# Two recurrence steps projected by one identity product, and the order of early transposes, prefix sums and register loads

**Trace summary.** The page is one execution under the profiler, slowest core; times in us unless marked ns, Lnnn a source line. Parts: engine busy times, 40 slices in busy tenths (PEclk is TensorE's granted clock), DMA queues, the critical chain, the costliest instruction groups (busy, mean ns, idle before and its releaser), DMA issues.

```text
span 399.9 us, 9502 instructions
## 1 busy us (share of the span) xinstructions
PE 371.8 (93%) x2596; PEld 270.2 (68%) x2597; DVE 220.8 (55%) x469; ACT 245.1 (61%) x507; POOL 105.1 (26%) x107
## 2 busy tenths in 40 slices
PE   5979999995999989879999999999999999999991
PEld 4759999963676655646776666766667766667770
DVE  0189999966697989995433343333333333333310
ACT  3766876687376756536666566666666666666630
POOL 1000000000078778300013323332223333223332
PEclk9997999998899999999999999999999999999996
DMA  7999999304477989969789787877777877777982
GB/s 194 432 424 433 428 378 289 108 2 113 76 178 188 222 181 230 173 166 181 164 146 148 134 158 140 155 141 151 134 146 142 156 146 140 142 143 140 142 147 31
DMA packets 137437, 73.38 MB, mean 183 GB/s; under 512 B 115008, under 2 KB 134464, under 8 KB 136256
## 3 DMA queue, kind: packets, MB, share of 16 engines
q1 hardware_dynamic: 130544, 63.94, 65.3%
q0 software_dynamic: 6864, 9.08, 12.8%
HBM read 28.76 MB, written 16.46 MB: 113 GB/s over the span
## 4 chain that ended last, share of the span: by engine, by line
PE 74%; DVE 12%; issue 5%; DMA 3%; ACT 2%; SPq 1%; another core or an unknown queue 1%; POOL 1%; POOLq 0%; DVEq 0%; ACTq 0%
PE z L996 27%; PE py L1084 26%; PE z L1008 9%; PE z L981 4%; PE z L948 3%; PE px L1093 2%; DVE w_slots L517 2%; DVE w_slots L516 2%; DVE recurrence_w L580 2%; DVE space L580 2%; PE px L988 1%; DMA out<-space 1%; PE py L948 1%; DVE space L594 1%; PE z L961 1%
## 5 line engine op out<-in xcount | busy, mean ns | idle before, releaser
L1084 PE MATMUL py<-w_slots,space 128*128 (+1 forms) x1272 | 150.4, 276 | 7.9 <-DMA space<-recurrence_w 4.3
L1084 PEld LDWEIGHTS py<-w_slots,space 128*128 128x128 f16 x1272 | 124.8, 99 | 26.8 <-DVE space L594 5.1
L996 PE MATMUL z<-w_slots,x_hi 128*128 (+1 forms) x424 | 126.2, 379 | 1.4 <-issue 1.2
L850 ACT ACTIVATE space<-z,tile_scales 128x512 f32<-128x512 f32 x106 | 72.5, 684 | 56.2 <-PE z L996 36.4
L442 POOL DMA_INDIRECT out<-space x37 | 57.5, 1554 | 173.7 <-issue 106.0
L996 PE MATMUL z<-w_slots,x_lo 128*128 (+1 forms) x212 | 80.3, 379 | 0.0
L580 DVE SCALAR_TENSOR_TENSOR recurrence_w<-space,tile_scales,recurrence_w 128x512 f16<-128x512 f32 x54 | 40.4, 750 | 64.5 <-ACT recurrence_w L855 35.4
L580 DVE SCALAR_TENSOR_TENSOR space<-space,tile_scales 128x512 f16<-128x512 f32 x52 | 39.0, 750 | 61.6 <-ACT space L855 53.3
L996 PEld LDWEIGHTS z<-w_slots,x_hi 128*128 128x128 f16 x424 | 41.5, 98 | 42.5 <-issue 3.5
L517 DVE SCALAR_TENSOR_TENSOR w_slots<-w_slots,w_scale 128x1024 f16<-128x1024 f32 x36 | 46.2, 1285 | 1.3
L855 ACT ACTIVATE recurrence_w<-space,tile_scales 128x512 f16<-128x512 f32 x54 | 39.0, 723 | 9.6 <-ACT space L850 3.3
(11 more groups left out here) (114 smaller groups left out, 268.0 us busy)
## 6 DMA issues: line engine op xcount, KB each, us to landing
w_slots<-weights SPq DMA_DIRECT2D x9, 2048.0 KB, 30.3
sorted_rows<-pad_row SPq DMA_DIRECT2D x1, 5031.0 KB, 62.0
space<-sorted_rows SPq DMA_DIRECT2D x39, 129.0 KB, 2.4
space<-x_rows SPq DMA_DIRECT2D x16, 128.0 KB
out<-space SPq DMA_DIRECT2D x16, 128.0 KB
space<-x_cols SPq DMA_DIRECT2D x1, 1024.0 KB, 8.3
space<-recurrence_w SPq DMA_TRANSPOSE x54
space<-space SPq DMA_TRANSPOSE x52
```

The lines of the kernel that those rows point to most:

```text
L850: nc.scalar.activation(hidden[:, half], Z[p][h][:], ACT.Silu, scale=tile_scale(g, 0)).then_inc(hidden_ok, 1)
L996: last = nc.tensor.matmul(Z[p][h][:], x[:, p, k], weight(f, k * HID + h * BANK, BANK, part), start=k == 0 and x is x_hi and part == 0, sto ...
L1084: last = nc.tensor.matmul(PY[p][:, 0:D], hiddenT[:, p, low, q], weight(f, MATRIX + q * D, D, part), start=q == 0 and not low and part == 0 ...
```

**Starting point.**

| what | value |
|---|---|
| median of three runs | 397.96 us (396.52 to 399.16) |
| profiled execution, its own time | 401.65 us |
| profiled execution, its span | 399.9 us |
| TensorE busy | 371.8 us, 93% |
| ScalarE busy | 245.1 us, 61% |
| VectorE busy | 220.8 us, 55% |
| GpSimd busy | 105.1 us, 26% |
| chain that ended last | PE 74%, DVE 12%, issue 5%, DMA 3%, ACT 2% |
| mean granted TensorE clock | 0.975 of full speed |

**Computes.**

```python
xp = jnp.einsum('ntd,dh->nth', x, Wx) + b
def step(prev_h, xp_t):
    next_h = jnp.tanh(xp_t + prev_h @ Wh)
    return (next_h, next_h)
...
shared = silu(x_flat @ shared_w1.T) @ shared_w2.T     # hidden 1024
gate_logits = x_flat @ gate_w.T                       # 8 experts
top_k_gates, top_k_idx = jax.lax.top_k(gate_logits, 2)
top_k_gates = softmax(top_k_gates)
...
selected = sum of the two chosen experts, each weighted by its gate
x = x + shared + selected                             # x is 2 x 1024 x 256, f32
```

**Patch.** The projection of two steps comes by one identity product of 256 columns per half of the features. A pair of steps uses one pair of banks, each step half of a bank's columns, and the next pair of steps the other banks. The product for the first feature half of the next pair stands behind the first step, that for the second half behind the second step. In the second step the wait for the second tanh stands one product earlier. The loops over pairs run over two pairs, and ScalarE's second half of a round is written out. On SyncE the wait for three tiles and the two residual loads move behind the transposes of tile 0. On TensorE the prefix sums move between the high and the low part of the first down product. On GpSimd the register load and the waits for earlier additions move ahead of the wait for the sum to be added.

```diff
@@ -291,15 +291,11 @@
                          pad_row[:].unsqueeze(1).broadcast_to([P, SLOT_TILES, ROW])).then_inc(padded, 16)
             sp.dma_start(out[NTOK:NTOK + P, :], pad_row[:, 0:D]).then_inc(padded_out, 16)
 
-            sp.wait_ge(up_mm, 3 * HALVES)
             x_tiles = x_rows.rearrange("(t p) d -> t p d", p=P)
             out_tiles = out.rearrange("(t p) d -> t p d", p=P)
 
             def tile_of(dram, t):
                 return dram[bass.ds(t, 1), :, :].rearrange("a p d -> (a p) d")
-
-            for g in range(2):
-                sp.dma_start(x_res[:, g], x_tiles[g]).then_inc(x_res_in[g], 16)
 
             def store(g):
                 u = g % RING
@@ -329,6 +325,10 @@
 
             for g in range(TILES):
                 turn(g, g % 2)
+                if g == 0:
+                    sp.wait_ge(up_mm, 3 * HALVES)
+                    for n in range(2):
+                        sp.dma_start(x_res[:, n], x_tiles[n]).then_inc(x_res_in[n], 16)
                 if g > AHEAD:
                     store(g - AHEAD - 1)
                 if g == TILES - 3:
@@ -431,14 +431,14 @@
 
                 u = t % RING
                 waited(idx_ok, t + 1)
-                waited(y_ok, t + (TILES + 1))
-                if t >= 2:
-                    waited(added[(t - 2) % RING], outs_of(t + 2))
                 if 1 <= t <= RING:
                     waited(added[(t - 1) % RING], outs_of(t + 3))
                 elif t:
-                    waited(added[(t - 1) % RING], pool.value_load(neighbour_out[0:1, t:t + 1], min_val=16,
-                                                                  max_val=outs_of(SLOT_TILES + RING)))
+                    neighbour = pool.value_load(neighbour_out[0:1, t:t + 1], min_val=16, max_val=outs_of(SLOT_TILES + RING))
+                    waited(added[(t - 1) % RING], neighbour)
+                if t >= 2:
+                    waited(added[(t - 2) % RING], outs_of(t + 2))
+                waited(y_ok, t + (TILES + 1))
                 nc.gpsimd.indirect_dma_start(
                     out=out, out_offset=bass.IndirectOffsetOnAxis(token_idx[:, u:u + 1], 0),
                     in_=ys[:, u], in_offset=None, compute_op=ALU.add).then_inc(added[u], 16)
@@ -790,12 +790,12 @@
                 act.sem_inc(act_waited, 1)
                 nc.scalar.copy(states[:, :, 0, B:COLS], ends[:, :, 0:COLS - B]).then_inc(start_ok, 1)
 
-            def step_pair(z, h, r, i, find_at=None, starts_next=False):
+            def step_pair(z, h, r, i, p, find_at=None, starts_next=False):
 
                 for u in range(2):
                     for m in range(K):
                         act.wait_ge(z[m], i * 2 + (r * L + u + 1))
-                        nc.scalar.activation(column(m, i * 2 + u + 1), Z[u][m][:, 0:COLS], ACT.Tanh).then_inc(h[m], 1)
+                        nc.scalar.activation(column(m, i * 2 + u + 1), Z[p][m][:, u * COLS:(u + 1) * COLS], ACT.Tanh).then_inc(h[m], 1)
                     if starts_next and u == 1:
                         next_start(r + 1, states[:, :, L])
                     if find_at is not None:
@@ -809,17 +809,20 @@
             next_start(1, guess[:, L % 2])
             for r in range(1, SPECULATIVE_ROUNDS):
                 find_at = (FOUND_BY_DVE - 2) * CHUNKS + r * L
-                for half in range(2):
-                    act.wait_ge(w_in[find_at // CHUNKS + half], 16)
-                    with act.Fori(half * L // 4, (half + 1) * L // 4 - half) as i:
-                        step_pair(z_mm, h_ok, r, i, find_at)
+                act.wait_ge(w_in[find_at // CHUNKS], 16)
+                with act.Fori(0, L // 8) as j:
+                    for p in range(2):
+                        step_pair(z_mm, h_ok, r, j * 2 + p, p, find_at)
+                act.wait_ge(w_in[find_at // CHUNKS + 1], 16)
+                for i in range(L // 4, L // 2 - 1):
+                    step_pair(z_mm, h_ok, r, i, i % 2, find_at)
                 if r < SPECULATIVE_ROUNDS - 1:
-                    step_pair(z_mm, h_ok, r, L // 2 - 1, find_at, starts_next=True)
+                    step_pair(z_mm, h_ok, r, L // 2 - 1, 1, find_at, starts_next=True)
             for k in range(K):
                 act.wait_ge(h_ok[k], r * L + 2)
             for g in range(2):
                 shared_rows(g, g, x_hi_ok)
-            step_pair(z_mm, h_ok, r, L // 2 - 1, find_at)
+            step_pair(z_mm, h_ok, r, L // 2 - 1, 1, find_at)
             act.wait_ge(w_in[LAST], 16)
             act.wait_ge(bound_ok, 1)
             for c in range(WIDES // 2):
@@ -829,8 +832,9 @@
             same = act.value_load(same_count_u[0:1, 0:1], min_val=0, max_val=EXPECTED_SAME)
             with act.If(same != EXPECTED_SAME):
                 with act.Fori(0, GENERAL_ROUNDS) as r:
-                    with act.Fori(0, L // 2) as i:
-                        step_pair(z_mm_general, h_ok_general, r, i)
+                    with act.Fori(0, L // 4) as j:
+                        for p in range(2):
+                            step_pair(z_mm_general, h_ok_general, r, j * 2 + p, p)
                 for k in range(K):
                     act.wait_ge(h_ok_general[k], GENERAL_ROUNDS * L)
                 for g in range(2):
@@ -976,10 +980,13 @@
             pe.wait_ge(h0_in, 16)
             pe.wait_ge(xproj_ok, K * BLOCKS)
 
-            def inject(p, j):
+            def inject(p, i, m):
+                nc.tensor.matmul(Z[p][m][:, 0:BLOCK], identity[:], xproj[:, m, bass.ds(i * BLOCK, BLOCK)],
+                                 start=True, stop=True)
+
+            def inject_first():
                 for m in range(K):
-                    nc.tensor.matmul(Z[p][m][:, 0:COLS], identity[:], xproj[:, m, bass.ds(j * COLS, COLS)],
-                                     start=True, stop=False)
+                    inject(0, 0, m)
 
             def router(start, end):
 
@@ -998,38 +1005,43 @@
                                                 stop=k == K - 1 and x is x_lo)
                 last.then_inc(done, 1)
 
-            def pair(z, h, r, i, first, final, route=False):
+            def pair(z, h, r, i, p, first=False, final=False, route=False):
 
                 for u in range(2):
                     for k in range(K):
-                        if not (first and u == 0):
-                            pe.wait_ge(h[k], i * 2 + (r * L + u))
+                        if k == 0 and not (first and u == 0):
+                            pe.wait_ge(h[0], i * 2 + (r * L + u))
                         for m in range(K):
-                            last = nc.tensor.matmul(Z[u][m][:, 0:COLS], wh_sb[:, k, m * P:(m + 1) * P],
-                                                    column(k, i * 2 + u), start=False, stop=k == K - 1)
+                            if k + m == 1 and not (first and u == 0) and (m == 1) == (u == 1):
+                                pe.wait_ge(h[1], i * 2 + (r * L + u))
+                            last = nc.tensor.matmul(Z[p][m][:, u * COLS:(u + 1) * COLS], wh_sb[:, k, m * P:(m + 1) * P],
+                                                    column(k, i * 2 + u), start=False, stop=k == K - 1, skip_group_check=True)
                             if k == K - 1:
                                 last.then_inc(z[m], 1)
-                    if not (final and u == 1):
-                        inject(1 - u, i * 2 + u + 1)
+                    if not final:
+                        inject(1 - p, i + 1, u)
                     if route and i * 2 + u:
                         router(i * 2 + u - 1, i * 2 + u)
 
             def round_(z, h, r):
-                pair(z, h, r, 0, True, False)
-                with pe.Fori(1, L // 2 - 1) as i:
-                    pair(z, h, r, i, False, False)
-                pair(z, h, r, L // 2 - 1, False, True)
+                for i in range(2):
+                    pair(z, h, r, i, i, first=i == 0)
+                with pe.Fori(1, L // 4 - 1) as j:
+                    for p in range(2):
+                        pair(z, h, r, j * 2 + p, p)
+                for i in range(L // 2 - 2, L // 2):
+                    pair(z, h, r, i, i % 2, final=i == L // 2 - 1)
 
             for r in range(1, SPECULATIVE_ROUNDS - 1):
-                inject(0, 0)
+                inject_first()
                 pe.wait_ge(start_ok, r)
                 round_(z_mm, h_ok, r)
 
             pe.wait_ge(gate_in, 16)
-            inject(0, 0)
+            inject_first()
             pe.wait_ge(start_ok, SPECULATIVE_ROUNDS - 1)
             for i in range(L // 2):
-                pair(z_mm, h_ok, SPECULATIVE_ROUNDS - 1, i, i == 0, i == L // 2 - 1, route=True)
+                pair(z_mm, h_ok, SPECULATIVE_ROUNDS - 1, i, i % 2, first=i == 0, final=i == L // 2 - 1, route=True)
 
 
             for k in range(K):
@@ -1074,10 +1086,19 @@
                 for h in range(HALVES):
                     up_half(p, f, h, up_mm)
 
+            def prefix_sums():
+                pe.wait_ge(picked_ok, 1)
```

(13 more changed lines are left out.)

**Forecast.** Behind the recurrence, VectorE's splitting and TensorE were taken to bound the kernel almost alike. Recurrence 1, the stage behind it 5.5 and tail 0.5 sum to 7 us, from 397.96 to 391; range 387 to 395.

**After the run.** The kernel now needs 1.7% less time.

| kernel | median us | lowest to highest | runs |
|---|---|---|---|
| before | 398.37 | 396.52 to 399.17 | 6 |
| with the change | 391.42 | 390.58 to 392.07 | 6 |

The ratio is 0.983, with a 95% interval of 0.980 to 0.986: 6.8 us less, or 6.95 by the medians. The profiled executions differ by more, 399.9 against 390.1 us of span, because the one of before was slower than its kernel's median (401.65 against 398.37) while the one after lies at it (391.78 against 391.42). So the traces show where time went, and how much it was is read from the times.

What follows compares the result with a forecast made beforehand.

Steps and rivals of the forecast that it cites:

- The stage behind the recurrence: Right behind the recurrence: earlier transposes and sums end TensorE's and VectorE's waits; some 6 us earlier, 5.5 kept.
- The fear that weight splits and row sorting would absorb the lead: Shared stage: stays tied to weight splits and GpSimd's row sorting, shared banks add tanh waits; time 396, within 1% 0.11.
- The prefix sums, counted in the same term: First down product: counts summed after its first 16 passes, near 96; VectorE's gates done near 97 and no wait.
- The recurrence, forecast at about 1 us: Exact rounds: 32 wide projection passes replace 64, saving 0 to 1.0 us a round; net about 1 us for both.
- booked that as a cost: Last pair of recurrence steps: no projection between its two steps to cover tanh, counted against the gain; no separate size.
- the forecast's own counter-case: Strongest way to the other side: weight splits and row sorting absorb the head start; time 396, within 1% 0.11.
- The tail, forecast at 0.5 us: Final additions: the register load leaves the path from an addition's input to its issue; 0.5 us less.
- the other half of the reasoning: Tail: the last issue at 393.42 still waits for the landing of the addition before; limits the tail's 0.5 us.

**Why the prediction was right, and where its steps missed.**

The forecast was 391 us, and 391.42 was measured. The main cause is that the DMA transposes of tile 0 no longer stand behind the residual loads and their wait for three finished tiles on SyncE. With them moved, and the prefix sums brought into the first down product, the kernel lost 6.2 us (3.9 to 8.5) while recurrence and additions stayed as they were; the whole change lost 6.8. With the transposes alone put back late in the changed kernel, only 2.0 us of the gain was left. That the sum of the forecast, 1 + 5.5 + 0.5 us, came within 0.2 us is in part luck: its largest term came out 0.7 us larger, within the interval, and of its first hardly anything seems to arrive in the whole, as told below.

**The stage behind the recurrence, forecast at 5.5 us.** The mechanism held. TensorE's idle time ahead of the first down product went from 3.87 to 0.84 us; the forecast had the transposes landing before TensorE came to that product, so these 0.84 us were missed. The product took 5.30 us before and 2.79 us where only the transposes were moved; VectorE's wait of 6.63 us for the sums vanished. The forecast read the granted clock of the slow product as 0.81 to 0.84; these are means over 10 us that take in other work, and over the product itself it was 0.50, against 1.00 where only the transposes were moved. The Trainium skill, "TensorE: Matmul & The Clock Gate", section "What's actually happening", puts the clock down to how busy TensorE has been, with 1.2 and 2.4 GHz as its two levels. The trace agrees: the clock was 1.00 from 90 to 95 us before, fell while TensorE stood still from 93.34 to 97.21, and was 0.50 over the product; it stayed at 1.00 after, and was 0.54 over product and sums when the late transposes were put back. The fear that weight splits and row sorting would absorb the lead did not come true for this part: by the traces the chain of sorted tiles starts 9.1 us earlier, as tile 2's low half starts 8.2 us earlier.

**The prefix sums, counted in the same term.** The forecast had VectorE free of its wait because the sums come after 16 passes. The transposes did that alone: with the sums left behind all 24 passes VectorE waited 0.28 us in the changed kernel, and not at all with only the transposes moved. Early sums are worth something where transposes are late: 2.8 us, with VectorE's wait down from 6.63 to 3.98 us. The two effects overlap.

**The recurrence, forecast at about 1 us.** Alone it measured 1.3 us (0.1 to 2.5), so the size was right; the step that missed is where it comes from. The forecast set 64 passes of 128 columns, at about 0.12 us each, against 32 of 256 columns, "between twice that, 0.22, and twice the f32 pass, 0.25", and so up to 1.0 us a round. Its own rows give less for the narrow pass: a step of 1.49 us less 1.04 for the recurrence passes leaves 0.45 for four, 0.11 each, and then the wide pass saves next to nothing. So it was: in round two, where steps are written out on TensorE, two passes of 256 columns fill the same 0.44 us as four of 128. Before (projection, then the router that follows it):

```profile
61.48 0.61 PE L981 MATMUL z<-space,identity 128*128 128x128 f32 x4
...
61.92 0.51 PE L988 MATMUL px<-gate_sb,states 128*128 128x8 f32 x4
```

and after:

```profile
57.28 0.60 PE L984 MATMUL z<-space,identity 128*128 128x256 f32 x2
57.72 0.51 PE L995 MATMUL px<-gate_sb,states 128*128 128x8 f32 x4
```

A steady step there went from 1.787 to 1.763 us, the mean of twelve. The cost went by columns, not by passes. At an equal clock the recurrence is 1.41 us shorter all the same. Round one gives 0.77; its steps still take 1.49 us where both engines loop, and 1.39 or 1.32 us in the part where ScalarE's, then also TensorE's, are written out. The last step of round two gives 0.45: the last pair has no projection between its steps. The forecast booked that as a cost, since nothing then covers tanh; tanh cost less than the removed product, and the step took 1.34 instead of 1.79 us. That the looped steps are held by address computing was seen only as register instructions between the tanh pairs, and was not tried.

In the traces next to nothing of the 1.41 us arrives at tile 2 where the transposes are early. From the start of the last tanh to tile 2's low half there pass 17.18 us in the changed kernel (79.86 to 97.04), and 1.40 less, 15.78, with the old recurrence and otherwise the same transposes and sums (80.64 to 96.42). VectorE sets this: its queue has the last early weight split ahead of the low halves of the first states, and from there to tile 2's low half it takes 15.77 us in the changed kernel (81.27 to 97.04) and 15.69 with the old recurrence (80.73 to 96.42), waiting some 2 us in all in both. That split starts between 79.37 and 80.46 us in all eight traces, whichever the recurrence, so a recurrence that ends earlier does not move it. This is the forecast's own counter-case in small: a weight split absorbs a head start. TensorE then waits for the low halves. Split, low halves, first up product:

```profile
80.06 1.28 DVE L517 SCALAR_TENSOR_TENSOR w_slots<-w_slots,w_scale 128x1024 f16<-128x1024 f32 x1
...
81.27 0.75 DVE L545 SCALAR_TENSOR_TENSOR x_lo<-states,x_hi 128x256 f16<-128x256 f32 x2
...
81.83 0.59 PE L1003 MATMUL z<-w_slots,x_hi 128*128 128x512 f16 x2 [0.74 <-DVE x_lo L545]
```

The wait is 0.74 us here, 0.25 to 1.12 in the three other kernels with the new recurrence; with the old recurrence there is none. The Trainium skill, same page, section "Architectural detail: the array is 16× 32×32, not 1× 128×128", calls VectorE's queue strictly first in, first out; the rows agree: the low halves start as the split ends, though ScalarE had their high halves ready 2.8 us before (77.76 + 0.71 = 78.47).

**The tail, forecast at 0.5 us.** The register load left the path from the input to the issue, as forecast; the other half of the reasoning did not hold: "the last issue at 393.42 still waits for the landing of the one before". ScalarE's last scaled tile before, whose end at 391.87 lets the sum be added:

```profile
391.40 0.47 ACT L876 ACTIVATE space<-py,space 128x256 f32<-128x256 f32 x1 [3.47 <-PE py L1084]
```

and after, with the last addition:

```profile
382.21 0.47 ACT L880 ACTIVATE space<-py,space 128x256 f32<-128x256 f32 x1 [3.04 <-PE py L1105]
...
383.48 1.55 POOL L442 DMA_INDIRECT out<-space  x1 [1.96 <-DMA out<-space]
```

The trace names a landing both times, but the issue follows the end of ScalarE's tile by 1.55 us before (393.42 less 391.87) and by 0.80 us after. The last but one addition has 1.53 and 0.80. In the changed kernel with late transposes the trace names ScalarE, again with 0.79 us. So the last issue went by ScalarE's tile and a fixed distance, which the new order cut by 0.75 us; the landing came at about the same moment (393.36 before, by the chain of waits). In the kernel with the recurrence alone the distance is 1.65 us, and there the landing may have held it. What of the 0.75 us is the register load, and what the waits for earlier additions that moved with it, was not taken apart. All this was read from traces; the new order was not run alone.

The parts, 6.2 and 1.3 us measured alone and the tail's 0.75, add to about 8, the whole to 6.8. The traces suggest the reason: the recurrence's gain stops at VectorE's queue, and 6.2 and 0.75 alone make nearly 7. The times fit this but their intervals are too wide to show it: recurrence and additions, added to early transposes and sums, took the gain from 6.2 to 6.8 us, and added to early sums alone, from 2.8 to 2.0 us.

**What to carry to other kernels.**

When a queue issues several transfers in program order, look at what each one waits for: a wait that only the residual loads needed held back the transposes on the critical path for 4 us, and behind it TensorE ran a product at half its clock. Price a wait by what restarts behind it, the idle time, the slow product and the second engine that waits, and try the fixes alone and undone, since two of them can remove the same wait. Read a clock over the slow product itself, as a wider window hides it. Fewer, wider products of the same columns saved next to nothing here; and what a shorter stage saves can stop at another engine's queue, as the recurrence's 1.41 us did in the traces at VectorE's weight splits.

**What the runs showed of the hardware that was not expected.**

Unchanged code started at different clocks. From 28 to 41 us the granted clock was 0.74 in the profiled execution of before, and 1.00 in that of the kernel that differs from it only in the transposes far behind this stretch. The first eight recurrence passes took 2.08 us there and 1.16 here; from first to last tanh it was 52.29 against 50.36 us.

```profile
28.00:41.00 13.00, 11.93 (x98) 11.32 (x99) 11.93 (x19) 9.29 (x32) 0.40 (x1) 1.00 1.00 427
```

So 1.93 us of the execution of before are the clock at the recurrence's start and no effect of the change. The execution after had 0.87 there and lost 0.55 us by it: 49.51 us from first to last tanh, against 48.96 in the kernel that has only the new recurrence, at 1.00. Of the 9.8 us between the two profiled spans some 1.4 are thus the clock. The Trainium skill, "TensorE: Matmul & The Clock Gate", section "What's actually happening", says that the number of slow products when a kernel starts varies from run to run of one kernel; these rows show the like 28 us into a kernel.
